# TensorE's order of work inside one step of an attention loop: scores first or scores last

## Chip, cores and metric

The kernel runs on one core of one Trainium2 chip. The metric is the device time of one execution in microseconds (us), as a median of runs.

## What is computed

The whole program is a network of four layers on a residual stream of 8 x 512 tokens of 128 channels, each layer an attention-like part and a feed-forward part. The change touches only the first one, attention with 16 heads of 8 channels and relative positions (cut to what matters):

```python
q = split_heads(hidden_states @ Wq + bq)        # 8 batches, 16 heads, 512 tokens, 8 channels
k = split_heads(hidden_states @ Wk + bk)
v = split_heads(hidden_states @ Wv + bv)
scores = einsum('bhqd,bhkd->bhqk', q, k) / scale
c2p = take_along_axis(einsum('bhqd,hpd->bhqp', q, pos_k), c2p_pos)          # 64 log buckets of i - j
p2c = swapaxes(take_along_axis(einsum('bhkd,hpd->bhkp', k, pos_k), p2c_pos))
probs = softmax(scores + (c2p + p2c) / scale)
ctx = einsum('bhqk,bhkd->bhqd', probs, v)
out = layernorm(ctx @ Wo + bo + hidden_states) * ln_scale + ln_bias
x = x + out + einsum('bsi,oi->bso', hidden_states, sign(weight))
```

## The kernel before

The first layer has 8 x 16 = 128 pairs of batch and head, and four row blocks of 128 queries to a head: 512 row blocks. Every engine walks through the same numbered steps u = 0, 1, 2, ... by a list written out by hand, and does at step u what stands there for it, a block v at a time. The engines meet only at semaphores. One batch is 64 steps, and the pattern below repeats in each of the 8 batches. r is u modulo 64.

For one row block v, in the order of its dependences:

- `scores(v)` (TensorE, lines 548 on): two transposes of band data into the PSUM bank `v % 3` (line 577) and two bf16 matmuls added to it (line 580). It waits for `s_ex >= v - 2`: the exponential of block v - 3 must have left that bank.
- `add(v)` (VectorE, on the PSUM bank in place, 128x192 or 128x256) and `most(v)`, the reduction to the negated row maximum (line 193).
- `exp(v)` (ScalarE, line 167): the exponential into one of three SBUF buffers `PB[v % 3]`. It waits for the maximum and for the transpose of block v - 3.
- `p_tr(v)` (TensorE, line 335): four 128x128 transposes into PSUM bank `3 + v % 2`. It waits for `exp(v)`, and, as that bank has to be free, for `to_a >= v - 1`, the copy-out of block v - 2.
- `p_out(v)` (ScalarE, line 171): that copy-out, into `ptb`.
- `pv` (TensorE, M = 9 rows, N = 512): probabilities times v, four pieces to a group of four heads, at steps u with (u - 21) % 16 in 0, 2, 4, 6.

Beside them, `g_of` (TensorE, line 157, four matmuls) makes the relative-position data of a later head in bank `B_G`, and `g_out` (VectorE, 128x512) takes it out; from step 8 on they come at every even step, in steps 0 to 7 at each one. `g_of` waits for the `g_out` before it. `small` names the projections of the next batch and the output work of the last (q, k, v, far, g0, heads, ct, mo, sw), 12 uses in 64 steps, which share bank `B_M`.

VectorE at step u does `add(u-1)`, then `g_out` if there was a `g_of` at u - 1, then `most(u-1)`, then side work. ScalarE does

```python
exp(u - 2)
p_out(u - 5)
```

and then side work (splits, copies of projections). GpSimd masks the band data that `add` needs, SyncE issues the transfers. These orders don't change.

Of the kernel before, what the change touches and what calls it, by code (L numbers as in the profile page):

```python
# [14 lines left out]
NBH = NB * NH  # L15
# [127 lines left out]
def flat(ap):  # L143
    return ap.rearrange("p a b -> p (a b)")
# [11 lines left out]
def mm(pe, out, lhsT, rhs, start, stop):  # L156
    return pe.e.matmul(out, lhsT, rhs, start=start, stop=stop)  # L157
# [70 lines left out]
def program(nc, a, out):  # L228
    ctx = ExitStack()
    with ctx:  # L230
# [102 lines left out]
        def tr(pe, out, in_):  # L333
            k = in_.shape[0]
            return pe.e.transpose(out, in_, ident[0:k, 0:k])  # L335
# [56 lines left out]
        def band_bank(n, x):  # L392
            return PS[:, 4 if n < 2 and x else B_G, :]
# [8 lines left out]
        G_AT = {0: (2, 0), 1: (2, 1), 2: (3, 0), 3: (3, 1), 4: (4, 0), 5: (4, 1), 6: (5, 0), 7: (5, 1)}  # L402
# [46 lines left out]
        def small(u):  # L449

            b, r = divmod(u, 64)
            uses = []
            if b >= 1 and r in (ENDS[b]["heads"], ENDS[b]["ct"], ENDS[b]["mo"], ENDS[b]["sw"]):
                uses += [(k, b - 1, 3 if k == "heads" else 0) for k in ("heads", "ct", "mo", "sw") if ENDS[b][k] == r]
            if b + 1 < NB:
                uses += [(k, b + 1, 0) for k, at in AHEAD.items() if r == at]
            if b < NB and r in HEADS:
                uses.append(("heads", b, HEADS.index(r)))
            return uses
# [13 lines left out]
        def loaded(en, G):  # L473
            en.wait_ge(opl[G % OPN], 64 * (G // OPN + 1))
# [5 lines left out]
        def l0_pe(pe):  # L480
# [6 lines left out]
            def bank(use):  # L487
                what, b, _ = use
                i = number[use]
                if i >= 5:  # L490
                    pe.wait_ge(*emptied[i - 1])
                return small_bank(what, b)

            def small_mm(use):
                what, b, g = use
                ps = bank(use)
                if what in ("q", "k"):
                    ins = mm(pe, ps, wq if what == "q" else wk, XT[:, b * SEQ:b * SEQ + SEQ], True, True)
                elif what == "far":
                    pe.wait_ge(*emptied[number["q", b, 0]])  # L500
                    pe.wait_ge(*emptied[number["k", b, 0]])
                    pe.wait_ge(sel_ok, 1)
                    for x in range(2):
                        ins = mm(pe, ps[32 * x:32 * x + 32, :], flat(SEL[:, x]), XF[:, x, :], True, True)
                elif what == "g0":
                    pe.wait_ge(*emptied[number["k", b, 0]])
                    for x in range(2):
                        for q in range(4):
                            ins = mm(pe, ps[:, 64 * x + 16 * q:64 * x + 16 * q + 16], XF[:, x, q * 128:q * 128 + 128], SELD[:, x],
                                     True, True)  # L510
                elif what == "v":
                    for q in range(4):
                        i = b * 4 + q
                        ins = mm(pe, ps[:, q * 128:q * 128 + 128], XT[:, i * 128:i * 128 + 128], wv, True, True)
                elif what == "heads":
                    pe.wait_ge(os_c, 4 * b + g + 1)
                    for q in range(4):
                        ins = tr(pe, ps[:, q * 128:q * 128 + 128], OS[:, q * 128:q * 128 + 128])
                elif what == "ct":
                    pe.wait_ge(*emptied[number["heads", b, 3]])  # L520
                    for q in range(4):
                        ins = tr(pe, ps[:, q * 128:q * 128 + 128], CT[:, q, :, :, :].rearrange("p g h d -> p (g h d)"))
                elif what == "mo":
                    pe.wait_ge(*emptied[number["ct", b, 0]])
                    for q in range(4):
                        i = b * 4 + q
                        band(ps[:, q * 128:q * 128 + 128], XT[:, i * 128:i * 128 + 128], ident, True)
                        ins = add(ps[:, q * 128:q * 128 + 128], CTT[:, q * 128:q * 128 + 128], wo, True)
                else:
                    pe.wait_ge(sgn, 1)  # L530
                    for q in range(4):
                        i = b * 4 + q
                        ins = mm(pe, ps[:, q * 128:q * 128 + 128], XT[:, i * 128:i * 128 + 128], sw, True, True)
                ins.then_inc(m_mm, 1)

            def g_of(n, x):
                G, hh = divmod(n, 4)
                loaded(pe, G)
                if n >= 2:
                    pe.wait_ge(g_o, 2 * n + x)  # L540
                elif n:
                    pe.wait_ge(g_o, x + 1)
                for q in range(4):
                    ins = mm(pe, band_bank(n, x)[:, q * 128:q * 128 + 128], OP[G % OPN][x][:, hh, q * 128:q * 128 + 128],
                             PGO[:, x, n % 16, :], True, True)
                ins.then_inc(g_mm, 1)

            def scores(v):

                n, ib = divmod(v, 4)  # L550
                G, hh = divmod(n, 4)
                (OQ, OL), OU = OP[G % OPN], OPU[G % 2]
                S = PS[:, v % 3, :]
                loaded(pe, G)
                loaded_u(pe, G)
                if v >= 3:
                    pe.wait_ge(s_ex, v - 2)
                pe.wait_ge(rd[n % 3], 16 * (n // 3 + 1))
                q = OQ[:, hh, ib * 128:ib * 128 + 128]
                band(S[:, 128 * ib:128 * ib + 128], frame(n, ib, 64, 192), ident, True)  # L560
                if ib == 0:
                    band(S[:, 128:256], frame(n, 1, -64, 64), ident, False)
                elif ib == 3:
                    band(S[:, 256:384], frame(n, 2, 192, 320), ident, False)
                else:
                    beside = S[:, 128 * ib - 64:128 * ib]
                    band(strided(beside, (192, 2), (1, 64)), frame(n, ib - 1, 192, 320), halves_swapped, False)
                far_step = 128 * ib + 64
                add(S[:, 0:far_step], q, OL[:, hh, 0:far_step], True)
                add(S[:, far_step:512], q, OU[:, hh, far_step:512], True).then_inc(s_mm, 1)  # L570
# [5 lines left out]
            def band(out, lhsT, rhs, start):  # L576
                pe.e.matmul(out, lhsT, rhs, start=start, stop=start, is_transpose=True, skip_group_check=True)  # L577

            def add(out, lhsT, rhs, stop):
                return pe.e.matmul(out, lhsT, rhs, start=False, stop=stop, skip_group_check=True)  # L580

            def p_tr(v):
                T = PS[:, 3 + v % 2, :]
                pe.wait_ge(s_ex, v + 1)
                if v >= 2:
                    pe.wait_ge(to_a, v - 1)
                for jb in range(4):
                    ins = tr(pe, T[:, jb * 128:jb * 128 + 128], PB[v % PBN][:, jb * 128:jb * 128 + 128])
                ins.then_inc(t_mm, 1)

            def pv(G, jb):
                b, g = divmod(G, 4)
                OB = PS[:, B_PV, :]
                if jb == 0:
                    pe.wait_ge(to_a, 16 * G + 16)
                    pe.wait_ge(*emptied[number["v", b, 0]])
                    if G:
                        pe.wait_ge(os_c, G)
                for hh in range(4):
                    ins = mm(pe, OB[32 * hh:32 * hh + 9, :], VA[b % 2][:, jb, g * 4 + hh, :], ptb[:, (4 * G + hh) % PTN, jb, :],  # L600
                             jb == 0, jb == 3)
                if jb == 3:
                    ins.then_inc(pv_mm, 1)
# [26 lines left out]
            pe.wait_ge(*emptied[number["v", 0, 0]])  # L630
            for u in range(STEPS0):
                n, ib = divmod(u, 4)
                if n < NBH:
                    scores(u)
                if 0 <= u - 4 < 4 * NBH:
                    p_tr(u - 4)
                if u in G_AT:
                    g_of(*G_AT[u])
                for use in small(u):
                    small_mm(use)  # L640
                G, r = divmod(u - 21, 16)
                if 0 <= G < 4 * NB and r in (0, 2, 4, 6):
                    pv(G, r // 2)
# [2256 lines left out]
```

## Time and profile before

| | |
|---|---|
| median of 3 runs | 2109.77 us (2109.47 to 2111.68) |
| profiled execution, own time | 2109.77 us |
| its span in the profile | 2107.9 us |
| mean granted clock of TensorE over the span | 0.965 |
| stretch of the loop that the diff touches | about 48 to 845 us |

The profiled execution's own time is the median itself; what lies around the span is 1.9 us. Engines in the rows: PE is TensorE, PEld its weight loads, DVE VectorE, ACT ScalarE, POOL GpSimd. A timeline row gives start, duration, engine, line, operation, output and input, count, and in brackets the idle time before it with its releaser.

### The profile page before, as it was taken

Reading aid. Unit: us, or ns where it says so; the run is one execution under the profiler, and the core shown is the slowest. Engines: PE = TensorE matmul, PEld = TensorE weight load, DVE = VectorE, ACT = ScalarE, POOL = GpSimd, SP = SyncE. Lnnn points to the kernel's source line nnn. Section 1 sums busy time; section 2 is a strip of 40 time slices with the busy share of each in tenths; the row PEclk is TensorE's granted clock in tenths of the full one; section 3 lists DMA queues with packets and bytes.
Section 4 is the critical chain, followed back from the end, with each engine's and each line's share of the span. In section 5 each row is a group of like instructions: output and inputs, shape, how many; then the busy total and the mean of one; then the engine's idle time right before and its main releaser. Section 6 shows DMA issues by size and latency. Waiting matters only on the chain.

```text
span 2107.9 us, 38803 instructions
## 1 busy us (share of the span) xinstructions
PE 1911.7 (91%) x13494; PEld 1464.8 (69%) x13494; DVE 1685.2 (80%) x3903; ACT 1469.3 (70%) x2914; POOL 1214.1 (58%) x1026
## 2 busy tenths in 40 slices
PE   4899999999999998687986999999999888889998
PEld 3667676767667676554683888888887666668797
DVE  7899999989898998377197888888888787764686
ACT  5788888888878788154235767777777777776575
POOL 3878888787878875167062555555555554437300
PEclk7999999999999999599998999999999999999999
DMA  6999898899989884201000000000001000012000
GB/s 189 340 311 319 287 321 282 312 306 310 313 286 319 285 300 172 91 1 39 1 1 6 1 1 1 1 1 1 1 1 32 0 1 1 1 34 87 11 2 41
DMA packets 72264, 263.99 MB, mean 125 GB/s; under 512 B 10822, under 2 KB 30406, under 8 KB 71558
## 3 DMA queue, kind: packets, MB, share of 16 engines
q1 hardware_dynamic: 71126, 256.53, 35.8%
q10 hardware_dynamic: 944, 4.98, 0.6%
q8 instruction: 108, 1.77, 0.4%
q14 instruction: 86, 0.70, 0.1%
HBM read 140.17 MB, written 121.31 MB: 124 GB/s over the span
## 4 chain that ended last, share of the span: by engine, by line
PE 41%; ACT 7%; DVE 6%; POOL 1%; issue 1%; DVEq 0%; ACTq 0%; POOLq 0%
PE PS L157 11%; PE PS L161 8%; PE PS L335 8%; PE PS L163 8%; PE PS L162 7%; ACT AR L167 3%; ACT L167 1%; DVE DR L181 1%; DVE AR L185 1%; ACT PT L171 1%; DVE PT L181 1%; POOL AR L176 1%; DVE AR L181 1%; DVE AR L193 1%; ACT AR L171 1%
## 5 line engine op out<-in xcount | busy, mean ns | idle before, releaser
L167 ACT ACTIVATE AR<-PS,AR 128x512 f32<-128x512 f32 x1024 | 697.7, 689 | 213.5 <-DVE AR L193 105.4
L193 DVE TENSOR_REDUCE AR<-PS 128x1 f32<-128x512 f32 x896 | 615.2, 687 | 92.5 <-PE PS L163 77.3
L335 PE MATMUL PS<-ident,AR 128*128 128x128 f32 x3816 | 582.0, 277 | 30.0 <-DVE PT L181 15.0
L157 PE MATMUL PS<-AR 128*128 128x128 bf16 (+7 forms) x4126 | 488.7, 358 | 53.1 <-DVE AR L1375 14.2
L335 PEld LDWEIGHTS PS<-ident,AR 128*128 128x128 f32 x3816 | 444.0, 142 | 123.7 <-issue 42.9
L181 POOL TENSOR_TENSOR AR<-AR 128x512 f32<-128x512 f32 (+6 forms) x325 | 389.1, 1216 | 208.0 <-DVE AR L181 91.4
L176 POOL TENSOR_SCALAR AR<-AR 128x512 f32<-128x512 f32 (+1 forms) x146 | 252.8, 1732 | 272.3 <-DVE AR L1743 203.7
L171 ACT ACTIVATE AR<-PS 128x512 f32<-128x512 f32 (+3 forms) x596 | 346.6, 586 | 80.5 <-PE PS L335 46.4
L157 PEld LDWEIGHTS PS<-AR 128*128 128x128 bf16 (+4 forms) x4126 | 290.9, 131 | 134.5 <-issue 61.7
L171 ACT ACTIVATE PT<-PS 128x512 fp32r<-128x512 f32 x320 | 191.3, 598 | 165.1 <-PE PS L335 130.5
L181 DVE TENSOR_TENSOR AR<-PS,AR 128x512 f32<-128x512 f32 (+3 forms) x321 | 211.5, 659 | 69.9 <-PE PS L157 58.0
L181 DVE TENSOR_TENSOR PT<-PS,PT 128x512 fp32r<-128x512 f32 x320 | 217.2, 679 | 8.5 <-ACT PT L171 8.5
L181 DVE TENSOR_TENSOR PS<-PS,AR 128x192 f32<-128x192 f32 (+1 forms) x512 | 200.2, 391 | 28.8 <-PE PS L580 17.6
L181 POOL TENSOR_TENSOR AR<-XN,AR 128x192 f32<-128x192 f32 (+1 forms) x170 | 201.8, 1209 | 37.0 <-DMA XN<-scr 33.2
L580 PE MATMUL PS<-AR 128*128 128x448 bf16 (+4 forms) x1088 | 208.2, 274 | 0.0
L181 POOL TENSOR_TENSOR AR<-AR,XN 128x512 f32<-128x512 f32 x144 | 154.0, 1075 | 57.4 <-DVE AR L181 40.5
L577 PE MATMUL PS<-ident,XN 128*128 128x128 f32 x680 | 140.2, 288 | 23.3 <-ACT AR L167 21.9
L577 PEld LDWEIGHTS PS<-ident,XN 128*128 128x128 f32 x680 | 72.1, 142 | 115.1 <-issue 68.7
L161 PE MATMUL PS<-MH,XNr 128*128 128x512 f32 x256 | 122.6, 479 | 6.2 <-ACT AR L167 3.8
L580 PEld LDWEIGHTS PS<-AR 128*128 128x128 bf16 (+1 forms) x1088 | 111.0, 105 | 6.0
L161 PE MATMUL PS<-PT,VW 128*128 128x512 f32 x256 | 101.9, 398 | 0.0
L163 PE MATMUL PS<-MH,XNr 128*128 128x512 f32 x256 | 101.4, 396 | 0.0
(175 smaller groups left out, 2958.8 us busy)
## 6 DMA issues: line engine op xcount, KB each, us to landing
scr<-AR SPq DMA_DIRECT2D x128, 800.0 KB, 4.4
XN<-scr SPq DMA_DIRECT2D x85, 768.0 KB, 6.4
AR<-scr SPq DMA_DIRECT2D x43, 768.0 KB, 6.5
AR<-qsc SPq DMA_DIRECT2D x96, 192.0 KB
qsc<-AR SPq DMA_DIRECT2D x16, 384.0 KB, 4.0
qsc<-AR SPq DMA_DIRECT2D x16, 256.0 KB, 4.5
AR<-in_wgu SPq DMA_DIRECT2D x16, 256.0 KB, 3.1
qsc<-AR SPq DMA_DIRECT2D x16, 128.0 KB, 3.9
```

Of the source, the lines that this page charges most:

```text
L157: return pe.e.matmul(out, lhsT, rhs, start=start, stop=stop)
L161: pe.e.matmul(out, l[0], r[0], start=start, stop=False)
L162: pe.e.matmul(out, l[1], r[0], start=False, stop=False)
L163: return pe.e.matmul(out, l[0], r[1], start=False, stop=stop)
L167: return ac.e.activation(out, in_, func, bias=bias, scale=scale, accum_out=accum)
L171: return ac.e.activation(out, in_, ACT.Copy, bias=0.0, scale=1.0)
L176: return en.e.tensor_scalar(out, in0, s1, None, op0)
L181: return en.e.tensor_tensor(out, in0, in1, op)
L193: return dv.e.tensor_reduce(out, in_, AX.X, ALU.max, negate=True)
L335: return pe.e.transpose(out, in_, ident[0:k, 0:k])
L577: pe.e.matmul(out, lhsT, rhs, start=start, stop=start, is_transpose=True, skip_group_check=True)
L580: return pe.e.matmul(out, lhsT, rhs, start=False, stop=stop, skip_group_check=True)
```

## The change

Inside one step of the loop in `l0_pe`, TensorE's calls stand in another order. Before: scores, transposes of block u - 4, `g_of`, small work, `pv`. After: small work, `g_of`, transposes of block u - 4, scores, `pv`. No wait, buffer, size or other engine's order is changed.

```diff
             for u in range(STEPS0):
                 n, ib = divmod(u, 4)
+                for use in small(u):
+                    small_mm(use)
+                if u in G_AT:
+                    g_of(*G_AT[u])
+                if 0 <= u - 4 < 4 * NBH:
+                    p_tr(u - 4)
                 if n < NBH:
                     scores(u)
-                if 0 <= u - 4 < 4 * NBH:
-                    p_tr(u - 4)
-                if u in G_AT:
-                    g_of(*G_AT[u])
-                for use in small(u):
-                    small_mm(use)
                 G, r = divmod(u - 21, 16)
                 if 0 <= G < 4 * NB and r in (0, 2, 4, 6):
                     pv(G, r // 2)
```

## Rows read from the trace of the kernel before

**Rows 1.** The page's first line: span and instructions.

```profile
span 2107.9 us, 38803 instructions
```

**Rows 2.** Windows: stretch, busy us of PE, PEld, DVE, ACT, POOL, granted clock, DMA.

```profile
55.00:845.00 790.00, 749.51 (x6593) 542.80 (x6595) 712.00 (x1496) 643.84 (x1157) 629.49 (x570) 1.00 0.87 297
...
860.00:900.00 40.00, 27.55 (x105) 22.62 (x106) 13.57 (x65) 10.37 (x19) 7.71 (x9) 0.51 0.32 120
```

**Rows 3.** Windows inside one batch of 64 steps.

```profile
453.00:475.00 22.00, 22.00 (x200) 15.98 (x199) 18.70 (x36) 19.81 (x38) 20.96 (x20) 1.00 0.96 324
475.00:480.00 5.00, 4.67 (x42) 3.20 (x40) 4.93 (x11) 4.22 (x9) 4.89 (x5) 1.00 1.02 372
...
495.00:502.00 7.00, 5.99 (x54) 4.71 (x53) 6.76 (x17) 5.34 (x10) 5.66 (x6) 1.00 0.88 304
502.00:515.00 13.00, 13.00 (x118) 8.28 (x118) 12.33 (x34) 10.58 (x19) 10.24 (x11) 1.00 0.95 312
515.00:533.00 18.00, 16.23 (x145) 12.38 (x143) 16.29 (x34) 14.03 (x28) 15.34 (x14) 1.00 0.85 277
533.00:542.00 9.00, 9.00 (x88) 6.55 (x86) 8.39 (x20) 7.41 (x14) 8.24 (x8) 1.00 0.85 287
542.00:548.00 6.00, 5.57 (x49) 4.38 (x46) 5.90 (x17) 4.78 (x10) 4.02 (x5) 1.00 0.76 267
```

**Rows 4.** Waits from 100 to 800 us: total us, times, longest us.

```profile
PEld PS L577 <- ACT AR L167: 56.5, 100, 1.1
...
PE PS L577 <- ACT AR L167: 26.9, 50, 0.9
...
DVE AR L181 <- PE PS L157: 25.0, 97, 0.3
```

**Rows 5.** Timeline, where PE waits: blocks v = 48 to 51 of a batch.

```profile
520.50 0.49 ACT L167 ACTIVATE AR<-AR 128x128 f32<-128x128 f32 x1
...
521.78 0.68 DVE L193 TENSOR_REDUCE AR<-PS 128x1 f32<-128x512 f32 x1
...
522.49 0.69 ACT L167 ACTIVATE AR<-PS,AR 128x512 f32<-128x512 f32 x1 [0.43 <-DVE AR L193]
...
523.08 0.59 ACT L171 ACTIVATE AR<-PS 128x512 f32<-128x512 f32 x1
523.24 0.44 PE L577 MATMUL PS<-ident,XN 128*128 128x128 f32 x2 [0.25 <-ACT AR L167]
...
523.73 0.65 PE L335 MATMUL PS<-ident,AR 128*128 128x128 f32 x4
...
524.97 0.36 DVE L181 TENSOR_TENSOR PS<-PS,AR 128x192 f32<-128x192 f32 x1
```

**Rows 6.** Timeline, where PE is busy throughout: an even step, an odd one.

```profile
510.11 0.44 PE L577 MATMUL PS<-ident,XN 128*128 128x128 f32 x2
...
510.60 0.60 PE L335 MATMUL PS<-ident,AR 128*128 128x128 f32 x4
510.80 0.43 DVE L181 TENSOR_TENSOR PS<-PS,AR 128x256 f32<-128x256 f32 x1
511.04 0.39 PE L157 MATMUL PS<-AR 128*128 128x128 bf16 x4
511.26 0.39 PE L577 MATMUL PS<-ident,XN 128*128 128x128 f32 x2
...
511.46 0.69 DVE L181 TENSOR_TENSOR AR<-PS,AR 128x512 f32<-128x512 f32 x1 [0.23 <-PE PS L157]
...
512.07 0.68 DVE L193 TENSOR_REDUCE AR<-PS 128x1 f32<-128x512 f32 x1
512.27 1.05 PE L157 MATMUL PS<-AR 128*9 128x512 f32 x8
...
513.25 0.44 PE L577 MATMUL PS<-ident,AR 128*128 128x128 f32 x2
```

**Rows 7.** Timeline, among the first steps: a `g_of` and its wait.

```profile
58.81 0.40 PE L157 MATMUL PS<-AR 128*128 128x128 bf16 x4 [0.25 <-DVE AR L181]
```

## The prediction

> **What bounds the kernel now.** Read the windows first. The loop that the diff touches fills 790 of the 2107.9 us of the span, with TensorE (PE) busy 749.5, VectorE (DVE) 712.0, ScalarE (ACT) 643.8 and GpSimd (POOL) 629.5 of them, at a granted clock of 1.00 [rows 1, 2]. So no engine alone is the bound: PE idles 40.5 us, some 5 us in each batch of 64 steps (one batch takes 100 us). Cut one batch up and two kinds of stretch alternate [rows 3]. In 453 to 475, 502 to 515 and 533 to 542 PE is busy without a gap (480 to 495 is a fourth such stretch, not shown: 15.00 of 15.00). In 475 to 480, 495 to 502, 515 to 533 and 542 to 548 PE idles 0.33, 1.01, 1.77 and 0.43 us, and DVE is busy 4.93 of 5, 6.76 of 7, 16.29 of 18 and 5.90 of 6: there DVE sets the pace. `pv` (0.98 us from its start to the next scores, 512.27 to 513.25) comes only at 4 of every 16 steps, which makes PE the slow one there [rows 6]; DVE's side work makes it the slow one elsewhere.
>
> The waits say what PE waits for: the two transposes that open `scores` (L577) wait for ScalarE's exponential, 26.9 us in 50 times from 100 to 800 us (56.5 us in 100 times by the weight loads, which show the same waits with the slack of the matmul before them). DVE waits 25.0 us in 97 times for the matmuls of `g_of` [rows 4].
>
> **The timeline of such a wait** is what the forecast hangs on [rows 5]. Follow block 48 of a batch: maximum from 521.78, `exp(48)` at 522.49, `p_out(45)` right behind it at 523.08, to 523.67. `scores(51)` needs only `exp(48)` and starts at 523.24; 0.49 us later, at 523.73, `p_tr(47)` starts, which had to wait for `p_out(45)`. The two fit as today's order wants it: ScalarE's copy runs under PE's scores. DVE gets to `add(51)` at 524.97. The scores take 0.69 us to it where DVE is ready for them (510.11 to 510.80 [rows 6]), so they could have been 524.97 - 523.24 - 0.69 = 1.04 us later: PE is 1.04 us ahead of DVE.
>
> **The change, part by part.** The number of instructions stays, so no engine gets more or less work; what changes is who waits behind whom.
>
> (a) *Transposes ahead of scores.* At a PE step, `p_tr(u-4)` waits for `p_out(u-6)`, which on ScalarE stands behind `exp(u-3)`, the very thing that `scores(u)` waits for. With the transposes first, `scores(51)` would start at 523.73 + 0.44 = 524.17 (0.44 from four transposes to what follows, 510.60 to 511.04 [rows 6]) and not at 523.24: 0.93 us later after the same exponential. Since `p_tr`'s own wait ends later than that of the scores, there is nothing that it could use PE's idle time for. PE's lead over DVE falls from 1.04 to 524.97 - 524.17 - 0.69 = 0.11 us. At that DVE still isn't held up in a steady stretch, so the pace of each kind of stretch stays. But the lead is used at each change from a DVE-bound stretch to one that PE bounds: PE falls back by it before DVE has to wait, and that is time in which both engines work. Without it PE idles the 0.93 us. There are four such changes in a batch [rows 3], and 790 us hold 7.75 batches after the first steps (an estimate of mine from 100 us each): 31 x 0.93 = +28.8 us. Bounds: 0 (if the lead is never used), and 31 x 1.04 = 32 us for the lead whole.
>
> (b) *`g_of` ahead of scores.* Today `g_out` waits 0.23 us in an even step, since the matmuls at 511.04 come behind the transposes; this ends, 25.0 / 97 = 0.26 us each [rows 4, 6]. In a stretch that PE bounds, DVE's gain only makes it wait for the next scores. I credit it once at each change of stretch, where DVE starts 0.25 us ahead: 31 x 0.25 = -7.8 us. Bounds: 0, and -28 us if every wait counted (25.0 x 790 / 700).
>
> (c) *The first eight steps.* There each step has a `g_of`, and it waits for the `g_out` of the step before (0.25 us at 58.81 today, when scores and transposes of its step have already run [rows 7]). Put ahead of everything, it chains the steps: `add` 0.43 (510.80 to 511.46 less the wait of 0.23), `g_out` 0.69, `g_of` 0.22 (511.04 to 511.26), transposes 0.44, scores 0.69 = 2.47 us, against DVE's own 0.43 + 0.61 + 0.68 = 1.72 [rows 6]. That is +0.75 us in the four steps that have transposes and +0.31 in three that don't: +4 us, once. Bounds: 0 (a later wait may swallow it) and 4.
>
> (d) *ScalarE's side work.* Splits, copies and norms of 0.49 us (520.50 [rows 5]) stand behind `p_out`, and where one follows an even step the next exponential comes up to that much late. Today 1.04 us of lead hide it; 0.11 don't. Some four such operations of a batch lie in the DVE-bound stretches (those of steps r = 2, 20, 46 and 48): 31 x 0.49 = 15 us at most, 0 at least; I take 7, as DVE's side work covers about half of them.
>
> (e) *`small` ahead of the step.* It moves by less than a step, always with PE's work before and behind it, and it waits for copies that ended a step before: 0. If such a cover failed (heads at r = 62 stand close to the copy of the group's output at 60), it were 0.5 us in a batch, 4 us in all.
>
> (f) *In the stretches that PE bounds* the ring of even step, add, `g_out`, maximum, exponential, copy, transposes, scores three steps on takes 0.69 + 0.43 + 0.61 + 1.95 (521.78 to 523.73) + 0.44 = 4.12 us, while PE's own work for those three steps is 3.14 (510.11 to 513.25) + 0.49 + 0.44 = 4.07 [rows 5, 6]. They tie: 0 to +0.05 us for each pair of steps, taken as 0.
>
> Sum: 28.8 - 7.8 + 4 + 7 + 0 + 0 = +32 us. The profiled execution's own time is 2109.77 us (span 2107.9 and 1.9 around it), also the median: 2109.8 + 32 = 2141.8, so 2142 us.
>
> **The rivals.**
>
> *Faster.* VectorE's wait for `g_of` goes, and VectorE, not PE, is what counts: -28 us, 2082 us. The 97 waits speak for it. Against it: the one in rows 6 lies where PE has no gap. It decides if most of them lie in the stretches where PE idles.
>
> *No change.* The lead was never used: DVE's waits there are for GpSimd or for side work, and PE catches up by itself. POOL's 15.34 of 18 us in 515 to 533 [rows 3] speaks for it in one stretch of four. 2110 us, 4 either way.
>
> *Slower still.* The ring of (f) doesn't tie but binds. ScalarE is busy 19.81 of 22 us in 453 to 475 [rows 3], so `p_out` could come late by 0.2 us a pair: 59 us of a batch hold 19 pairs of 3.14 us, 19 x 7.75 x 0.2 = +29 us on top, 2171 us. It decides as soon as the copy comes more than a few hundredths late, since 4.12 already stands over 4.07.
>
> *The clock.* PE's gaps get longer, and its clock could fall. In 860 to 900 us, where PE was busy 27.55 of 40 us, the granted clock was 0.51, that is the 1.2 GHz level; in 495 to 502, at 5.99 of 7, it was 1.00 [rows 2, 3]. If all 32.5 us of PE's work in the DVE-bound stretches of a batch took twice as long, it were +252 us, 2362 us at the worst. The Trainium skill, "TensorE: Matmul & The Clock Gate", section "A second HAM failure mode: psum-queue depth-cycling", tells of a kernel whose short idle times between PSUM banks made the clock swing between its two levels. By that rule this change would bring the rival about; the rows of today's kernel, whose gaps are of the same kind, show 1.00 in every stretch of the batch, so the trace so far disagrees.
>
> **How the numbers follow.** Forecast 0.68, slower still 0.10, the clock 0.02, no change 0.08, faster 0.12. What a measurement of this kernel can tell from no change is about 0.2%, 4 us. Slower: 0.68 + 0.10 + 0.02 = 0.80; same 0.08; faster 0.12. The forecast's own terms reach from 2110 (only the least of each, with the credit taken once) to 2110 + 32 + 4 + 15 + 4 = 2165. The range takes in the slower rival and the upper half of no change: 2108 to 2172 leaves out the faster case, the clock and half of no change, 0.18.
>
> **What the next profile would show.** (a) In the DVE-bound stretches `scores` start behind `p_tr`, 1.68 us after the start of the exponential that they wait for (0.75 today), and PE's idle time in the loop grows from 40 to about 70 us; PE's waits move from L577 to L335, with ScalarE's copy (L171) as releaser. (b) DVE's 25.0 us of waiting for L157 are gone, and its waits for L580 grow from a few to some 40 us. (c) The first eight steps end some 4 us later. (f) Full PE stretches keep 3.14 us for two steps. Wrong would be: PE's idle time unchanged, or a granted clock below 1.00 in the loop. A batch should take some 103 to 104 us instead of 100.

## The result, and the profile after

The changed kernel took 2143.15 us (median of 4 runs, 2142.15 to 2145.38) against 2110.72 us before: a ratio of 1.0154, 95% interval 1.0139 to 1.017, some 32 us slower. The forecast was 2142 us. How much of that agreement is earned is the matter of the rest: two of its terms were far off, in opposite directions, and two more were off by 7 us each.

The page of the changed kernel, its first line and the clock in 40 slices:

```profile
span 2143.1 us, 38803 instructions
...
PEclk7899999999999999869998999999999989999999
```

Windows over the loop and what follows it (columns as in [rows 2]):

```profile
55.00:882.00 827.00, 754.38 (x6593) 540.69 (x6596) 710.64 (x1499) 640.18 (x1157) 630.68 (x570) 0.99 0.84 284
882.00:2143.00 1261.00, 1136.84 (x6792) 903.47 (x6784) 935.12 (x2249) 792.87 (x1718) 560.23 (x433) 0.95 0.05 15
```

The same instructions in 827 us instead of 790 [rows 2]. PE's idle time in the loop went from 40.5 to 72.6 us, and its busy time from 749.5 to 754.4, at a granted clock of 0.99 instead of 1.00: of the 37 us, 32 are waiting and 4.9 are the same matmuls taking longer. The other engines' work is unchanged. The maximum of the last row block, the reduction that started at 839.66 us before, now starts here:

```profile
877.30 0.69 DVE L193 TENSOR_REDUCE AR<-PS 128x1 f32<-128x512 f32 x1
```

That is 37.6 us later, where the span is 35.2 us longer: the loss lies in the loop, and 2.4 us of it come back behind it, for a reason that no run here looked for.

The waits from 100 to 800 us, to hold against [rows 4]:

```profile
PEld PS L157 <- DVE AR L181: 99.7, 113, 1.7
DVE PS L181 <- PE PS L580: 72.8, 108, 1.5
...
PEld PS L335 <- ACT AR L171: 36.8, 71, 0.8
PE PS L157 <- DVE AR L181: 21.2, 29, 1.3
PE PS L335 <- ACT AR L171: 15.9, 39, 0.5
...
PE PS L335 <- DVE X L181: 5.9, 6, 1.0
PE PS L157 <- ACT AR L167: 5.7, 6, 0.9
```

PE no longer waits at the scores (L577) but at what now stands ahead of them. PE itself idles 15.9 us at the transposes (L335, for the copy at L171), 21.2 us at `g_of` (L157), for VectorE's `g_out` before it, and 16.9 us at `small`: the last two rows, six waits each, one in each of six batches, and two more such rows of 3.8 and 1.5 us. (The rows of PEld, the weight loads, are longer, as they hold the matmul before as well.) VectorE's 25.0 us of waiting for `g_of` are gone, and it waits 72.8 us for the scores (L580), from 10.8 before.

The timeline of the same blocks as [rows 5], 48 to 51 of the same batch:

```profile
547.01 0.68 DVE L193 TENSOR_REDUCE AR<-PS 128x1 f32<-128x512 f32 x1
547.15 0.40 PE L157 MATMUL PS<-AR 128*128 128x128 bf16 x4 [0.34 <-DVE AR L181]
547.38 0.60 PE L335 MATMUL PS<-ident,AR 128*128 128x128 f32 x4
...
547.73 0.69 ACT L167 ACTIVATE AR<-PS,AR 128x512 f32<-128x512 f32 x1 [0.62 <-DVE AR L193]
...
548.26 1.08 PE L157 MATMUL PS<-AR,XT 128*128 128x128 f32 x8
548.31 0.59 ACT L171 ACTIVATE AR<-PS 128x512 f32<-128x512 f32 x1
...
549.18 0.60 PE L335 MATMUL PS<-ident,AR 128*128 128x128 f32 x4
...
549.62 0.38 PE L577 MATMUL PS<-ident,XN 128*128 128x128 f32 x2
...
550.26 0.36 DVE L181 TENSOR_TENSOR PS<-PS,AR 128x192 f32<-128x192 f32 x1
```

`exp(48)` starts at 547.73, its copy ends at 548.90, and `scores(51)` start at 549.62, 1.89 us after the exponential's start; it was 0.75. The prediction had 1.68 here. VectorE takes the block 0.64 us after that, about as soon as it is there (0.69 in [rows 6]): the lead is gone, as forecast. But the last thing ahead of the transposes isn't the copy, it is the v projection (548.26, 1.08 us), a part of `small`, which the prediction had put at nothing.

### The profile page after: what moved, and what is told of

Same layout as the page of the kernel before. It is cut to its first block, busy times and chain, and to the rows that moved or that the text cites. A ratio compares the mean times of both kernels' runs of the same rounds, so it can differ in the third digit from the quotient of the medians.

```text
span 2143.1 us, 38803 instructions
## 1 busy us (share of the span) xinstructions
PE 1916.4 (89%) x13494; PEld 1461.2 (68%) x13494; DVE 1684.1 (79%) x3903; ACT 1465.1 (68%) x2914; POOL 1212.3 (57%) x1026
## 4 chain that ended last, share of the span: by engine, by line
PE 40%; ACT 6%; DVE 6%; POOL 1%; issue 1%; DVEq 0%; ACTq 0%; POOLq 0%
PE PS L157 11%; PE PS L161 8%; PE PS L335 8%; PE PS L163 7%; PE PS L162 7%; ACT AR L167 3%; ACT L167 1%; DVE AR L185 1%; DVE DR L181 1%; ACT PT L171 1%; DVE PT L181 1%; POOL AR L176 1%; ACT AR L171 1%; DVE AR L193 1%; POOL X L181 0%
## 5 line engine op out<-in xcount | busy, mean ns | idle before, releaser
L335 PE MATMUL PS<-ident,AR 128*128 128x128 f32 x3816 | 586.1, 278 | 55.6 <-ACT AR L171 21.9
L157 PE MATMUL PS<-AR 128*128 128x128 bf16 (+7 forms) x4126 | 483.8, 359 | 81.6 <-DVE AR L181 33.1
L335 PEld LDWEIGHTS PS<-ident,AR 128*128 128x128 f32 x3816 | 435.7, 142 | 167.2 <-issue 54.6
L157 PEld LDWEIGHTS PS<-AR 128*128 128x128 bf16 (+4 forms) x4126 | 277.0, 131 | 286.8 <-DVE AR L181 122.4
L171 ACT ACTIVATE AR<-PS 128x512 f32<-128x512 f32 (+3 forms) x596 | 346.2, 586 | 79.8 <-PE PS L335 47.5
L171 ACT ACTIVATE PT<-PS 128x512 fp32r<-128x512 f32 x320 | 191.4, 598 | 166.5 <-PE PS L335 132.5
L580 PE MATMUL PS<-AR 128*128 128x448 bf16 (+4 forms) x1088 | 208.4, 275 | 0.0
L577 PE MATMUL PS<-ident,XN 128*128 128x128 f32 x680 | 131.5, 276 | 0.0
L580 PEld LDWEIGHTS PS<-AR 128*128 128x128 bf16 (+1 forms) x1088 | 110.9, 104 | 6.6
L162 PE MATMUL PS<-MH,XL 128*128 128x512 f32 x256 | 101.5, 397 | 0.0
```

What stands on the lines that cost most here:

```text
L162: pe.e.matmul(out, l[1], r[0], start=False, stop=False)
L171: return ac.e.activation(out, in_, ACT.Copy, bias=0.0, scale=1.0)
```

## The experiments

In what follows "x us over before" is the ratio to the runs of before made with it, times 2110. The four orders on TensorE first.

**Transposes alone ahead of the scores.**

```diff
-                if n < NBH:
-                    scores(u)
                 if 0 <= u - 4 < 4 * NBH:
                     p_tr(u - 4)
+                if n < NBH:
+                    scores(u)
                 if u in G_AT:
```

> Only the transposes of block u-4 move ahead of scores(u); g_of and small stay behind. Copy theory (the prediction's a: transposes wait for ScalarE's copy, scores behind them): the greater part of the loss stands here, 31 x 0.93 = 29 us less what VectorE's side work covers, so +20 to +32 us over before. Matmul theory (it is g_of that holds PE up, since it waits for VectorE's g_out of two steps earlier: 99.7 us in 113 waits in the changed kernel against 36.8 us in 71 for the copy): +0 to +12 us.

Measured: 2128.29 us, ratio 1.0072 (1.0055 to 1.009), +15 us. Its waits, 100 to 800 us:

```profile
PEld PS L335 <- ACT AR L171: 92.5, 143, 1.6
...
DVE PS L181 <- PE PS L580: 57.1, 99, 1.2
```

The wait for the copy is there, in full view, but the price is half of the prediction's term, between the two forecasts made for this run. Laying the start of every maximum beside that of before shows where: it falls back 0.52 us at block 22 of each batch, 0.54 at 38, 0.48 at 56 and 0.38 at blocks 2 and 4 together (medians of six batches), and nowhere else by more than 0.15. Those are the four changes of stretch of [rows 3], and 1.92 us a batch is 14.9 us in 7.75 batches. The place was right, the 0.93 us each were not.

**`g_of` alone ahead of the scores.**

```diff
+                if u in G_AT:
+                    g_of(*G_AT[u])
                 if n < NBH:
                     scores(u)
                 if 0 <= u - 4 < 4 * NBH:
                     p_tr(u - 4)
-                if u in G_AT:
-                    g_of(*G_AT[u])
```

> Only g_of moves ahead of scores(u). Copy theory: the first eight steps cost 4 us and VectorE's wait for g_of goes, so -4 to +5 us. Matmul theory: most of the loss is here, +20 to +32 us, with PE waiting at g_of (L157) for VectorE.

Measured: 2101.5 us, ratio 0.995 (0.9934 to 0.9965), 11 us faster than before, beyond what either theory gave. By itself this part of the change is a gain. The maxima come 0.16 to 0.20 us earlier at blocks 4, 22, 40 and 56 (medians of six batches), much as the prediction had it, and 0.1 us earlier at six more blocks, where it had nothing. Whether the 99.7 us of waiting at `g_of` in the changed kernel slow it down is the question of the fourth kernel.

**`small` alone ahead of the scores.**

```diff
+                for use in small(u):
+                    small_mm(use)
                 if n < NBH:
                     scores(u)
@@
-                for use in small(u):
-                    small_mm(use)
```

> Only small moves ahead of scores(u). Both theories: within 4 us of before. A third (bank B_M's waits for VectorE, 7.6 us of weight loads waiting for X at L335 in the changed kernel): +4 to +8 us.

Measured: 2133.35 us, ratio 1.0101 (1.008 to 1.0123), +21 us, more than any other part, and outside all three expectations. The profiled execution is the longest of the four, 2138.89 us; what this adds is taken up with the clock, at the end. Timeline of its steps 2 and 3 of a batch, then of step 15:

```profile
465.51 0.69 ACT L167 ACTIVATE AR<-PS,AR 128x512 f32<-128x512 f32 x1 [0.28 <-DVE AR L193]
...
466.57 1.27 ACT L167 ACTIVATE AR<-PS,AR 128x512 f32<-128x512 f32 x2
...
467.31 1.13 PE L157 MATMUL PS<-XT,AR 128*128 128x512 f32 x2 [1.15 <-ACT AR L167]
...
468.28 0.38 PE L577 MATMUL PS<-ident,XN 128*128 128x128 f32 x2
...
468.91 0.37 DVE L181 TENSOR_TENSOR PS<-PS,AR 128x192 f32<-128x192 f32 x1 [0.85 <-PE PS L580]
...
486.82 1.96 PE L157 MATMUL PS<-AR 128*128 128x16 f32 x16 [0.70 <-ACT AR L171]
...
488.62 0.42 PE L577 MATMUL PS<-ident,XN 128*128 128x128 f32 x2
...
489.30 0.37 DVE L181 TENSOR_TENSOR PS<-PS,AR 128x192 f32<-128x192 f32 x1 [1.85 <-PE PS L580]
```

Two things stand ahead of the scores now. The wait: the k projection at 467.31 needs the bank that ScalarE's copy of q leaves (the first of the two at 466.57), and that copy runs behind the exponential of its step (465.51), so PE idles 1.15 us (0.70 us at 486.82 for g0). And the work: 0.97 us of k, 1.80 us of g0 that used to run while VectorE reduced. VectorE then stands 0.85 and 1.85 us without a block.

**The changed kernel with `g_of` alone put back behind the scores.**

```diff
-                if u in G_AT:
-                    g_of(*G_AT[u])
                 if 0 <= u - 4 < 4 * NBH:
                     p_tr(u - 4)
                 if n < NBH:
                     scores(u)
+                if u in G_AT:
+                    g_of(*G_AT[u])
```

> The changed kernel with g_of alone put back behind scores(u): small, transposes, scores, g_of, pv. Copy theory: +25 to +35 us over before, as the changed kernel but for the 4 us of the first steps. Matmul theory: +0 to +15 us, most of the loss gone.

Measured: 2144.28 us, ratio 1.0147 (1.013 to 1.0164), +31 us: no different from the changed kernel. So the waits at `g_of` there are not what slows it down, and the gain of `g_of` in front doesn't show in company. The parts alone give 15 - 11 + 21 = +25 us; all of them +32. The 7 us between are about as much as the intervals leave open; that `g_of` is worth 11 us alone and nothing in company is clear of them.

The second set asks what the transposes' half is made of.

**The order of before, and one wait more.** Nothing is moved; the scores wait for the copy that the transposes of their step need.

```diff
                 if v >= 3:
                     pe.wait_ge(s_ex, v - 2)
+                if v >= 6:
+                    pe.wait_ge(to_a, v - 5)
```

> The order of before, with one wait added: scores(v) waits for the same copy that the transposes of its step wait for (to_a >= v - 5), nothing else. Copy theory, as e1 has sized it: a lead shorter by the wait of about 0.49 us (523.24 to 523.73) at 31 changes of stretch, +13 to +17 us, as much as e1. If the transposes' own 0.44 us in front of the scores were what costs, this would cost next to nothing: under +5 us.

Measured: 2128.56 us, ratio 1.0088 (1.0073 to 1.0103), +19 us, the interval reaching to the +15 us of the transposes and to the upper edge of the forecast. Its maxima fall back 0.50, 0.50 and 0.53 us at blocks 22, 38 and 56, just as there, and the last maximum of the loop comes 19.8 us after that of before here, 19.4 us there. (Both are more than 14.9 us: the first batch loses over 3 us, and two batches of before's trace take 98.4 us instead of 100.) So the wait alone costs it all, and the 0.44 us of transposes ahead of the scores cost nothing.

**ScalarE's copy ahead of its exponential**, with three orders on TensorE: that of the changed kernel, that of before, and transposes first.

```diff
-                if 0 <= u - 2 < 4 * NBH:
-                    exp(u - 2)
                 if 0 <= u - 5 < 4 * NBH:
                     p_out(u - 5)
+                if 0 <= u - 2 < 4 * NBH:
+                    exp(u - 2)
```

> The changed kernel, with ScalarE's copy p_out(u-5) ahead of exp(u-2) instead of behind it, so that the transposes no longer wait for a copy that stands behind the exponential. If the copy is what the transposes-first part costs (e1: +15 us), this takes away about 15 us: +15 to +20 us over before. If the order on PE alone costs it, whatever ScalarE does: +33 us as the changed kernel.

> The kernel before, with ScalarE's copy ahead of its exponential. A control for the other two: the exponential comes up to 0.6 us later where ScalarE is late, the copy earlier. Copy theory: PE's scores wait for the exponential alone, so -3 to +8 us.

> Transposes ahead of scores (as e1) with ScalarE's copy ahead of its exponential (as e6). Copy theory: e1's +15 us are gone against e6, -3 to +3 us to it. If transposes in front cost by themselves: +15 us over e6 as over before.

Measured: with the changed order 2117.65 us, 1.0033 (1.0022 to 1.0045), +7 us; with the order of before 2106.62 us, 0.998 (0.997 to 0.9989), -4 us; with transposes first 2090.76 us, 0.9912 (0.9895 to 0.9929), **-19 us, the fastest kernel of this study**. The first and the last are 8 and 11 us faster than was expected of them; the second, the control, is at the lower edge of its forecast. ScalarE's swap is worth 4 us by itself, 26 us under the changed order and 34 us under transposes first. Once the copy no longer stands behind the exponential, transposes ahead of the scores turn from +15 into -14 us (0.9912 against 0.998): they fill the time in which PE waits for the exponential. Its waits at the scores (100 to 800 us), with the swap, in the order of before:

```profile
PE PS L577 <- ACT AR L167: 27.2, 64, 0.9
```

and with transposes first, where the wait for the copy is down to 1.4 us, from 44.6 without the swap:

```profile
PE PS L577 <- ACT AR L167: 10.2, 27, 0.5
...
PE PS L335 <- ACT AR L171: 1.4, 7, 0.2
```

Windows of 100 to 800 us, transposes first, without and with the swap:

```profile
100.00:800.00 700.00, 654.07 (x5801) 475.62 (x5799) 621.57 (x1316) 560.36 (x1010) 557.89 (x506) 1.00 0.88 298
```

```profile
100.00:800.00 700.00, 682.49 (x6089) 495.57 (x6088) 644.12 (x1389) 586.85 (x1061) 584.18 (x528) 1.00 0.91 311
```

PE idles 45.9 us in the one and 17.5 in the other.

**`small`, cut in two:** k and g0 alone ahead of the scores, and all the rest alone (with `not in` for `in`).

```diff
+                for use in small(u):
+                    if use[0] in ("k", "g0"):
+                        small_mm(use)
                 if n < NBH:
                     scores(u)
```

> Of small, only the projections k (step r = 3) and g0 (r = 15) ahead of scores; all the rest as before. Both wait for a copy of ScalarE that stands behind its exponential (in e3's trace 1.15 and 0.70 us), and g0 holds 1.8 us of TensorE's work. If that is what small-first costs (e3: +22 us): +12 to +20 us. If it is spread over all twelve uses: under +6 us.

> The other half: q, far, v, heads, ct, mo and sw ahead of scores, k and g0 behind. With the cost in k and g0: +2 to +8 us. With the cost spread over all: +15 us or more.

Measured: 2117.46 us, 1.0034 (1.0022 to 1.0047), +7 us, and 2118.87 us, 1.004 (1.0025 to 1.0055), +8 us. The first lies between its two forecasts, with an interval of 5 to 10 us nearer to the spread cost; the second ends at the upper edge of the lower one. The cost isn't in one place: two of the twelve uses make half of what can be seen apart, and 6 us appear only when all twelve are in front. By the medians alone these 6 us could be noise; the traces show most of them. From the maximum of block 12 of a batch to that of block 18, before takes 9.94 us, k and g0 alone 10.15, the rest alone 9.99, and `small` whole 11.18 us in three of six batches, where the clock is the same 1.00. (In the other three it is 12.22 us, with a fall of the clock.) That is 1.0 us a batch more than the halves add up to, 6 us in six batches. 0.75 of it is at block 15. With k and g0 alone in front, g0 runs right behind `g_of` without a wait (the twenty matmuls at 471.75), and VectorE stands 1.10 us:

```profile
471.75 2.29 PE L157 MATMUL PS<-AR 128*128 128x128 bf16 x20
...
474.56 0.37 DVE L181 TENSOR_TENSOR PS<-PS,AR 128x192 f32<-128x192 f32 x1 [1.10 <-PE PS L580]
```

With `far` (step r = 13) in front as well it was 0.70 us of waiting and 1.85 us, in the timeline above.

**The first eight steps:** the changed kernel, with `g_of` behind the scores there alone.

```diff
-                if u in G_AT:
+                if u >= 8 and u in G_AT:
                     g_of(*G_AT[u])
@@
                     scores(u)
+                if u < 8:
+                    g_of(*G_AT[u])
```

> The changed kernel with g_of put back behind scores in the first eight steps alone. The prediction's c: 4 us less than the changed kernel, +28 to +31 us over before; in the trace the sixteenth block's maximum some 4 us after that of before instead of 6.4. If a later wait swallows it: +33 us.

Measured: 2141.94 us, 1.0142 (1.0126 to 1.0158). Against the changed kernel's 1.0154 that is 2.5 us less, which the intervals don't tell from nothing. The traces do: the sixteenth block's maximum comes 6.4 us after that of before in the changed kernel and 4.1 us here. The chain itself can be seen in the changed kernel's first steps, `g_of` after `g_of`, and the transposes behind the second:

```profile
57.33 0.38 PE L157 MATMUL PS<-AR 128*128 128x128 bf16 x4 [1.14 <-DVE AR L181]
...
59.64 0.61 PE L157 MATMUL PS<-AR 128*128 128x128 bf16 x4 [1.05 <-DVE AR L181]
60.04 1.06 PE L335 MATMUL PS<-ident,AR 128*128 128x128 f32 x4
...
63.08 0.61 PE L157 MATMUL PS<-AR 128*128 128x128 bf16 x4 [1.12 <-DVE AR L181]
```

2.31 us from the first to the second (the prediction's chain had 2.47), then 3.44. The second is not the chain alone: the four transposes take 1.06 us instead of the 0.61 at 57.55, as TensorE's clock has fallen to its 1.2 GHz level. Windows of 60 to 70 us, before and changed:

```profile
60.00:70.00 10.00, 5.17 (x35) 3.96 (x34) 5.36 (x11) 4.27 (x9) 8.05 (x8) 0.83 1.01 327
```

```profile
60.00:70.00 10.00, 6.72 (x37) 5.10 (x35) 4.56 (x10) 4.04 (x7) 6.29 (x7) 0.50 0.84 296
```

With `g_of` behind the scores in these steps the clock is 0.76 there. So some of the 2.3 us may be the clock's; no run parts the two.

**All that helped, together:** copy first on ScalarE; `g_of` (from step 8 on) and transposes ahead of the scores, `small` behind.

```diff
+                if u >= 8 and u in G_AT:
+                    g_of(*G_AT[u])
+                if 0 <= u - 4 < 4 * NBH:
+                    p_tr(u - 4)
                 if n < NBH:
                     scores(u)
-                if 0 <= u - 4 < 4 * NBH:
-                    p_tr(u - 4)
-                if u in G_AT:
+                if u < 8:
                     g_of(*G_AT[u])
```

> The three that helped together: g_of (from step 8 on) and transposes ahead of scores, small behind them, ScalarE's copy ahead of its exponential. If e7's -19 us and e2's -11 us add: -27 to -31 us, a ratio of 0.986. If g_of in front again waits for VectorE's g_out once PE's lead is short, as in the changed kernel: -15 to -20 us, no better than e7.

Measured: 2100.46 us, 0.995 (0.9934 to 0.9965), -11 us: worse than without `g_of` in front (-19). The largest wait of its weight loads from 100 to 800 us, and the part of it in which PE idles:

```profile
PEld PS L157 <- DVE AR L181: 151.5, 178, 1.8
...
PE PS L157 <- DVE AR L181: 37.0, 64, 1.4
```

With only `g_of` in front the same wait is this:

```profile
PEld PS L157 <- DVE AR L181: 45.3, 46, 2.0
```

There PE idles 23.6 us of it, and 3.7 us in the fastest kernel. So `g_of` in front pays alone and costs in company. The reading that fits is that transposes, which could have run, now stand behind it in the queue; which of the two orders, `g_of` or transposes first, would mend that wasn't run.

## Why the prediction came out as it did, point by point

**The frame held.** PE and VectorE take turns as the bound, and PE's lead at each change is what an order can waste. PE's idle time in the loop was forecast to grow from 40 to about 70 us; it is 72.6. A batch of 64 steps was to take 103 to 104 us; from maximum to maximum the seven measured ones take 98.4 (the last) and 103.8 to 104.4, against 94.7 and 98.4 to 100.0 before. VectorE's waits for the scores were forecast at some 40 us and are 72.8.

**(a) Transposes ahead of scores: the mechanism right, the term twice too large.** 31 x 0.93 = 28.8 us was forecast, +15 us (11.6 to 19) measured alone. The 0.93 us were the wait of 0.49 us and the 0.44 us of transposes. But transposes done ahead of the scores are work that PE no longer owes behind them; only the wait is lost: 31 x 0.49 = 15.2 us. The added wait alone shows it (+19, with the same 0.5 us at the same blocks), and so does the swap on ScalarE, which takes nearly all of the wait away and makes the same order 14 us faster than its own control.

**The sentence that transposes could use none of PE's idle time** was true of the order on ScalarE, not of the kernel: with copy and exponential exchanged they do.

**(b) `g_of` ahead of scores.** -7.8 us as a credit, and +4 for the first steps (c): -4 for this part as a whole. Alone it measures -11. The sign is right, the size 7 us short. And the term was added as if it stood by itself. In company it is lost: +31 us without it and +32 with it, and -19 against -11 with the swap (the latter with the first steps put right too). `g_of` waits for the `g_out` of two steps before, and the prediction priced that wait only in the first eight steps.

**(c) The first eight steps.** +4 us was forecast; the traces show 2.3 us taken back by undoing it, an unknown part of them the clock's.

**(d) ScalarE's side work.** +7 us. No kernel isolates it, but the trace with transposes alone in front speaks against it. An operation at step r delays the next exponential, for which the scores of block r + 2 wait. Blocks 48 and 50 don't fall back, and block 22 falls back 0.52 us, no more than 38 and 56, which have no such operation before them; blocks 2 and 4 together lose 0.38. So it was about 0.

**(e) `small` ahead of the step: the step that failed.** Put at 0, at most 4 us; +21 us measured, the largest part of the change. The prediction's reason was that it "waits for copies that ended a step before". The copy of q ends in ScalarE's side work behind the exponential and the copy of the same step, just what (a) was priced by, and the same question wasn't asked here. It also took PE's work for neutral wherever it stands; the k and g0 projections are 0.97 and 1.80 us of it, and VectorE stood 0.85 and 1.85 us.

**(f) The stretches that PE fills** keep their pace: no maximum of blocks 5 to 12, 23 to 28 or 39 to 42 falls back by more than 0.15 us in the typical batch. That step held.

So the sum was right by luck, by errors that cancel: (a) 14 too much, (b) and (c) together 7 too much, (d) 7 too much, (e) 21 too little, and the parts' interaction, 7 us, not in it at all. **The rivals:** faster, no change and a binding ring didn't come. The clock did, in a small way (below), and with it one of the prediction's own signs of being wrong, a granted clock below 1.00 in the loop: it is part of the 32 us, with some 5 us of longer matmuls in the loop, and not 252.

## What to carry to other kernels

Before an instruction is moved ahead of another on an in-order engine, ask of each one that moves what its last wait is, and what that releaser stands behind on its own engine; one whose releaser comes later than that of the instruction behind it makes that one late by the difference, and the work itself costs only where the next engine starves. Look at the releaser's order too: here one exchange on ScalarE turned the same order on TensorE from +15 to -19 us. And test the parts of a reordering one by one, because a total that agrees can hide a gain of 11 and a loss of 21 us.

## What the runs showed of the hardware

TensorE's clock fell inside the loop, where before it was 1.00 in every window of 10 us from 100 to 800. In the changed kernel:

```profile
430.00:440.00 10.00, 7.77 (x66) 6.06 (x65) 9.50 (x18) 7.34 (x14) 6.50 (x7) 0.92 0.54 189
440.00:450.00 10.00, 9.47 (x83) 7.69 (x81) 7.85 (x18) 7.21 (x13) 8.14 (x8) 0.91 0.80 270
...
640.00:650.00 10.00, 7.76 (x61) 6.66 (x58) 8.44 (x17) 7.36 (x15) 5.28 (x5) 0.83 0.62 225
```

With `small` alone in front there are eight such windows. One is this, and the timeline of PE in it shows the fall:

```profile
170.00:180.00 10.00, 9.30 (x70) 8.12 (x67) 6.42 (x13) 6.91 (x14) 8.84 (x9) 0.83 0.98 335
```

```profile
173.41 1.96 PE L157 MATMUL PS<-AR 128*128 128x16 f32 x16 [0.70 <-ACT AR L171]
...
175.69 0.64 PE L335 MATMUL PS<-ident,AR 128*128 128x128 f32 x4
...
176.75 1.06 PE L335 MATMUL PS<-ident,AR 128*128 128x128 f32 x4
```

Four transposes take 0.64 us and, a step later, 1.06: the 1.2 GHz level, after an idle time of 0.70 us and sixteen matmuls of only 16 columns. The prediction's rival was this, and the rule that it named (the Trainium skill, "TensorE: Matmul & The Clock Gate", "A second HAM failure mode: psum-queue depth-cycling") agrees with these windows as far as the level swings down and back. But the same idle time and the same sixteen matmuls at 486.82 brought no fall. Windows around g0 in two batches of this one trace:

```profile
380.00:390.00 10.00, 9.30 (x75) 8.61 (x74) 6.56 (x13) 6.99 (x14) 7.76 (x8) 0.83 0.97 326
484.00:494.00 10.00, 8.75 (x80) 7.92 (x80) 7.29 (x16) 7.06 (x15) 8.56 (x8) 1.00 0.98 328
```

The price of one fall is small: a window at 0.83 is a third of 10 us at half speed, so PE loses up to 1.7 us in it. Every kernel with `small` behind shows 1.00 in all such windows. With it in front there are none to eight: none in the one with the copy first and in the one with k and g0 alone, three with all the rest alone. The batches without a fall show what one costs under the same order: from block 12 to block 18 it is 12.22 us with a fall and 11.18 without, 1.04 us. The 6 us by which `small` costs more whole than in halves are therefore not the clock's in the main, as the 11.18 us hold 1.0 us of them in every batch. The falls come on top, and their number need not be the same in every execution: the last maximum of this one comes 30.5 us after that of before, and the execution is 5.5 us longer than the median of its four. What decides whether a fall comes stays open.
